# A decoder layer on one core: gate and keys of unit 7 moved behind the first scores, and the first norm moved ahead of unit 1's gate on VectorE

**Profiler page.** How to read it: one execution, slowest core, us unless ns; L and a number is a source line. 1 busy time by engine, 2 the same in 40 slices (tenths; PEclk the granted TensorE clock), 3 DMA queues, 4 the chain that set the end, 5 groups by cost and what they waited for, 6 DMA issues and landing times.

```text
span 310.1 us, 7671 instructions
## 1 busy us (share of the span) xinstructions
PE 265.6 (86%) x2452; PEld 221.8 (72%) x2452; DVE 236.6 (76%) x693; ACT 180.5 (58%) x448; POOL 192.7 (62%) x198
## 2 busy tenths in 40 slices
PE   4998859999999999999999968769877998999700
PEld 3453546878888788887888858669776888998700
DVE  4995088899899999999999895465876864768840
ACT  4654745284566746666465624447547757798810
POOL 4306953765848798997989877554416433364671
PEclk9999998999999999999999996979999999999975
DMA  5970020020201802010000011847437778887110
GB/s 166 353 300 34 2 68 0 3 70 0 70 2 38 320 21 78 26 36 25 13 11 28 2 34 47 223 121 192 136 106 206 206 199 228 269 245 217 39 32 1
DMA packets 20791, 32.31 MB, mean 104 GB/s; under 512 B 3758, under 2 KB 10242, under 8 KB 20624
## 3 DMA queue, kind: packets, MB, share of 16 engines
q1 hardware_dynamic: 17984, 27.40, 29.5%
q0 software_dynamic: 2400, 4.30, 4.0%
q10 hardware_dynamic: 368, 0.11, 0.2%
HBM read 26.97 MB, written 5.28 MB: 104 GB/s over the span
## 4 chain that ended last, share of the span: by engine, by line
PE 53%; DVE 19%; issue 7%; POOL 6%; ACT 5%; SPq 4%; DMA 3%; POOLq 1%; ACTq 0%
PE ps L434 17%; PE ps L543 6%; PE ps L528 5%; PE ps L423 5%; PE ps L376 4%; PE ps L447 4%; PE ps L398 3%; DMA late<-in_w1b 3%; POOL E L1247 2%; DVE E L932 2%; PE ps L479 2%; POOL expert_lists L1317 2%; DVE rsd L1160 2%; DVE late L878 2%; DVE mx L926 1%
## 5 line engine op out<-in xcount | busy, mean ns | idle before, releaser
L1247 POOL TENSOR_TENSOR E<-E,re 128x1024 f32<-128x1024 f32 x31 | 73.4, 2367 | 24.2 <-DVE re L942 23.7
L434 PE MATMUL ps<-E,cst 128*128 128x128 f32 x512 | 67.9, 287 | 7.5 <-DVE re L942 3.9
L434 PEld LDWEIGHTS ps<-E,cst 128*128 128x128 f32 x512 | 61.8, 198 | 15.8 <-ACT E L651 9.5
L1347 POOL DMA_INDIRECT out<-ot,xr x39 | 38.6, 990 | 39.3 <-ACT ot L800 32.5
L543 PE MATMUL ps<-sz,late 128*128 x312 | 43.6, 284 | 7.0 <-DVE rsd L1160 5.9
L528 PE MATMUL ps<-xrT,late 128*128 128x128 f32 x312 | 43.2, 282 | 4.0 <-DMA late<-in_w1b 2.6
L543 PEld LDWEIGHTS ps<-sz,late 128*128 128x128 f32 x312 | 38.7, 195 | 9.6 <-issue 9.6
L790 ACT ACTIVATE late<-ps,late 128x128 f32<-128x128 f32 x156 | 44.4, 380 | 0.0
L528 PEld LDWEIGHTS ps<-xrT,late 128*128 128x128 f32 x312 | 38.6, 195 | 6.1 <-DMA late<-in_w1b 5.9
L1317 POOL DMA_INDIRECT expert_lists<-x,idx x32 | 32.1, 1003 | 16.5 <-issue 8.7
L926 DVE TENSOR_REDUCE mx<-ps 128x128 f32<-128x1024 f32 x32 | 38.6, 1206 | 4.9 <-PE ps L423 3.9
(11 more groups left out here) (188 smaller groups left out, 425.2 us busy)
## 6 DMA issues: line engine op xcount, KB each, us to landing
late<-in_w1b SPq DMA_DIRECT2D x39, 322.0 KB, 3.7
xr<-expert_lists SPq DMA_DIRECT2D x39, 65.0 KB, 2.7
E<-in_x_t SPq DMA_DIRECT2D x8, 256.0 KB, 6.6
qbd<-in_ctx_t SPq DMA_DIRECT2D x8, 256.0 KB, 6.7
xk<-in_x_tok SPq DMA_DIRECT2D x8, 256.0 KB, 3.2
ct_in<-in_ctx_t SPq DMA_DIRECT2D x8, 256.0 KB, 3.1
sz<-in_w SPq DMA_DIRECT2D x1, 2048.0 KB, 9.7
out<-ot,xr POOLq DMA_INDIRECT x39, 3.1
```

The costliest lines, as they stand in the source:

```text
L434: last = mm(SM, ident, E[:, j, h, :], start=(h == 0), stop=(h == H - 1))
L1247: G.tensor_tensor(E[:, j, :, :], E[:, j, :, :], re[:, j % 2, :].unsqueeze(1).to_broadcast([P, H, P]), ALU.mult).then_inc(S["attn_ready"], 1)
L1347: G.indirect_dma_start(out=out, out_offset=bass.IndirectOffsetOnAxis(ap=xr[:, t % NR, P + 1:ROW].bitcast(U32), axis=0), in_=ot[:, t % NO, ...
```

**Timings so far.**

| | before |
|---|---|
| median of 3 runs | 310.88 us (310.78 to 311.73) |
| the profiled execution | 311.95 us, span 310.1 us |
| busy: TensorE, VectorE, ScalarE, GpSimd | 86%, 76%, 58%, 62% |
| VectorE: `early_gate(0)`, `early_gate(1)` | 20.06 to 22.56 us |
| TensorE: mix(0) | 21.65 to 23.60 us |
| VectorE: first norm of unit 0, L969 to L917 | 25.27 to 27.48 us |
| TensorE: queries(0) / gates(7) and keys(7) / mix(1) | 32.83 / 33.36 to 36.53 / 36.37 us |
| ScalarE: silu of one gate, copy of one unit's keys, variance L658 | 1.02, 0.59, 0.30 us |
| TensorE: head sum L434, scores L423 in the pipeline | 2.05, 1.15 us |

**Computes.**

```python
xc = xc * 0 + 1
...
out = y * jax.nn.silu(z) @ W_out.T
...
x = _layernorm(x + _L0_attn_ref(x, ...), axis=-1)
# cross-attention, 8 heads of 16; the softmax runs over the heads (axis=1)
scores = jnp.einsum('bhqd,bhkd->bhqk', q, k) / jnp.sqrt(jnp.float32(dh))
attn = jax.nn.softmax(scores, axis=1)
x = _layernorm(x + _L0_xattn_ref(x, ctx_1024, ctx_1024, ...), axis=-1)
# top-1 routing over 8 experts, 128 -> 512 -> 128, gelu
x = _layernorm(x + _L0_ffn_ref(x, ...), axis=-1)
```

**Patch.** On TensorE, gates(7) and keys(7) move from behind queries(0) to behind the first half of scores(0), in `unit(-1)`. They now write to banks 6 and 7 (gate) and 4 (keys) instead of 2, 3 and 7, with waits for those banks. The first scores wait for 7 gates and 1 set of keys instead of 8 of each; the first head sum waits for all 8. On VectorE, `early_gate(1)` moves from ahead of the router's weights to behind the first norm and `router_kept`, and two constant tables, split off as `position_tables`, go behind it. ScalarE's and GpSimd's order is the same.

```diff
+        def gate_banks(u):
+            return ps[:, 2 * (u % 2):2 * (u % 2) + 2, :] if u < UN - 1 else ps[:, 6:8, :]
+        def key_bank(u):
+            return ps[:, 4 + 3 * (u % 2), :] if u < UN - 1 else ps[:, 4, :]
...
             def gates(u):
...
+                if u == UN - 1:
+                    pe.wait_ge(S["k_copied"], UN - 2)
+                    pe.wait_ge(S["qbd_ready"], 1)
                 for c in range(2):
-                    last = mm(ps[:, 2 * (u % 2) + c, :], wz[:, c * P:(c + 1) * P], xt[:, u, :], start=True, stop=True)
+                    last = mm(gate_banks(u)[:, c, :], wz[:, c * P:(c + 1) * P], xt[:, u, :], start=True, stop=True)
...
             def keys(u):
...
-                at_least(pe, S["k_copied"], u - 1)
-                mm(ps[:, 4 + 3 * (u % 2), :], wqkvo[:, 1, :], ck[:, u, :], start=True, stop=True).then_inc(S["k_ready"], 1)
+                at_least(pe, S["k_copied"], u - 1 if u < UN - 1 else u)
+                mm(key_bank(u), wqkvo[:, 1, :], ck[:, u, :], start=True, stop=True).then_inc(S["k_ready"], 1)
...
             def queries(u):
...
                     if u == 0:
                         pe.wait_ge(S["wr_kept"], 1)
+                    else:
+                        at_least(pe, S["z_gated"], UN)
...
             def scores(u, k):
...
                     if u == 0:
-                        pe.wait_ge(S["k_copied"], UN)
-                        pe.wait_ge(S["z_gated"], UN)
+                        pe.wait_ge(S["k_copied"], 1)
+                        pe.wait_ge(S["z_gated"], UN - 1)
...
             def head_sum(u, j):
...
+                    if u == 0:
+                        pe.wait_ge(S["z_gated"], UN)
+                        pe.wait_ge(S["k_copied"], UN)
...
             def unit(a):                      # TensorE
                 context(a - 1, 3)
                 queries(a + 1)
-                if a == -1:
-                    gates(UN - 1)
-                    keys(UN - 1)
...
                 scores(a + 1, 0)
+                if a == -1:
+                    gates(UN - 1)
+                    keys(UN - 1)
...
             def router():                     # VectorE
...
                 V.tensor_scalar(g8[:, 0:16], wgs[:, :], g8[:, 18:19], None, ALU.mult).then_inc(S["router_norm"], 1)
+
+            def position_tables():
+
                 dve.wait_ge(S["consts_in"], 16)
                 link(V.tensor_scalar(base_b[:, :], rank, float(-CAP // P), float(NE * CAP // P), ALU.mult, ALU.add))
                 link(V.tensor_copy(before[:, :], before_f))
...
             def unit(a):                      # VectorE
                 if a == -2:
                     early_gate(0)
-                    early_gate(1)
                     router()
                 inverse(a, 1)
                 ln2(a - 1)
                 best_rank(a - 2)
                 ln1(a + 2)
                 if a == -2:
                     router_kept()
+                    early_gate(1)
+                    position_tables()
```

More of the change, by code:

```diff
@@ L639, in gate @@
                 act.wait_ge(S["z_ready"], u + 1)
-                A(sz[:, u, :, :], ps[:, 2 * (u % 2):2 * (u % 2) + 2, :], ACT.Silu).then_inc(S["z_gated"], 1)
+                A(sz[:, u, :, :], gate_banks(u), ACT.Silu).then_inc(S["z_gated"], 1)
             def copy_keys(u):
                 act.wait_ge(S["k_ready"], u + 1)
-                A(kt[:, u, :], ps[:, 4 + 3 * (u % 2), :], ACT.Identity).then_inc(S["k_copied"], 1)
+                A(kt[:, u, :], key_bank(u), ACT.Identity).then_inc(S["k_copied"], 1)
             def exps(u, j):
```

**Forecast.** From 20 to 44 us a single chain across engines bounds the kernel, with TensorE nearly full behind it. Normalization 3.3 us late, less the moved gates and keys, leaves the first exponential 2.2 late: 313.0 us, range 311.3 to 314.6.

**After the run.** The kernel now needs 1.1% more time.

The changed kernel is slower by about 1%: 315.23 us median of 6 runs (312.46 to 316.32) against 311.31 us of the kernel before (6 runs, 309.43 to 313.21). The ratio is 1.0108, 95% interval 1.0065 to 1.0151, so 2.0 to 4.7 us more. The ratios in this document leave out slow executions and are not the quotients of the medians beside them. The prediction had the sign and the wait on GpSimd; the time is 0.6 us above the top of its range.

What follows compares the result with a forecast made beforehand.

Steps and rivals of the forecast that it cites:

- the sign: Whole kernel: the change makes it slower, chance 0.81, against 0.12 for the same and 0.07 for faster.
- the wait on GpSimd: Before the first normalization: gate(2) waits for early_gate(1) and holds back the norm's power; normalization 3.3 us late.
- The earlier norm on VectorE: First norm on VectorE: starts some 1.6 us earlier, as early_gate(1) and the tables no longer precede it.
- TensorE's gate and keys behind the first scores: Between first queries and mix(1): gates(7) and keys(7), 2.6 us, move into TensorE's 3.61 us idle behind the first scores.
- The clock: Loss behind TensorE's 3.61 us idle (head sum 2.71, not 2.05) probably goes; longer idle before the queries brings a similar one.

**Why the prediction was right in direction and too low in time.**

Main cause: the change puts VectorE's gate of unit 1 behind the first norm, and GpSimd, whose gate of unit 2 waits for it, stands still until 28.71 us instead of 22.64; the first norm's power, the GpSimd operation that makes the norm's factors, sits behind that gate in GpSimd's order. The normalization of unit 0 starts at 32.53 us instead of 29.26. In the 4.45 us that TensorE then idles its clock falls to 1.2 GHz as well, which costs 2.8 us more than the clock cost before; with that idle time filled by products that nothing reads, the kernel takes 311.59 us although the wait is still there. With GpSimd's gate of unit 2 merely put behind the power, the same change takes 308.88 us against 311.84 before, ratio 0.9928 (0.9893 to 0.9962). VectorE's reordering alone takes 315.67 us (ratio 1.0132); TensorE's alone takes 308.95 us (0.9910).

The delay is in one stretch, from the normalization of unit 0 to the start of mix(2), behind which TensorE is full. Times are us in one execution of each kernel; the clock is read from slices of 1 us:

| kernel | normalization | mix(2) | between | clock fell near | median, us |
|---|---|---|---|---|---|
| before | 29.26 | 52.93 | 23.67 | 45.3 | 311.31 beside the changed kernel, 311.84 beside the others |
| changed | 32.53 | 57.79 | 25.26 | 31.8 and 48.9 | 315.23 |
| changed, power ahead of GpSimd's gate(2) | 30.27 | 51.13 | 20.86 | not | 308.88 |
| VectorE's part alone | 32.17 | 58.11 | 25.94 | 33.5 and 50.5 | 315.67 |
| TensorE's part alone | 29.24 | 51.70 | 22.46 | 43.7 | 308.95 |
| changed, idle time filled | 32.27 | 53.13 | 20.86 | not | 311.59 |

- GpSimd's wait: the prediction said that the gate of unit 2 would hold the power back, with the normalization near 32.5 us, 3.3 late. Right, 32.53 and 3.27. Some 0.3 of the 3.27 is a later start of this one execution: with VectorE's part alone and with the idle time filled, the same wait made the normalization 2.91 and 3.01 late, and the first norm on VectorE began 0.36 and 0.27 earlier there.
- The earlier norm on VectorE: the prediction expected it some 1.6 us earlier. It began at 23.86 instead of 25.27, 1.41 earlier (1.77 and 1.68 in the two kernels just named), but its variance on ScalarE at 27.28 instead of 27.51 (26.91 and 27.00). ScalarE reaches it only behind the copy of unit 5's keys, which ends then. So VectorE's part had 0.2 to 0.6 us to gain there, and its wait cost some 3. Even with GpSimd's power put ahead of the gate, the whole change takes 308.88 us and TensorE's part alone 308.95: no gain of VectorE's part is to be seen.
- TensorE's gate and keys behind the first scores: the prediction took 2.6 us out of the way to the first scores and had unit 7's silu, key copy and table load come back in front of the first exponential. Right: with TensorE's part alone the first scores came 2.59 us earlier (35.65 against 38.24) and the first exponential 1.20 earlier.
- The clock: this is the step that failed. The prediction said that the loss behind the idle time before the first head sum would probably go and that a similar one would come before the queries; in its sum the two cancel, at net nothing. The first half did not hold, and the second was too small. Filling the idle time shows what the clock costs the changed kernel: 25.26 us from normalization to mix(2) against 20.86, so 4.40 us. Before it cost 1.60 (head sum 2.71 instead of 2.05, second scores 2.09 instead of 1.15). So the clock added 2.8 us. The loss at the first head sum stayed (3.62 us instead of 2.05, so 1.57), and the new one, from the normalization to the first exponential, was 2.82 (15.36 against 12.54 us): the turn (the transposition of the normalized rows), the queries and mix(1) ran there at the low clock and took 0.46, 0.94 and 1.67 us longer, in part beside other work.
- The account at mix(2): 3.27 for the wait, less 1.2 for TensorE's move, plus 2.8 for the clock, is 4.87; measured 4.86. At the end the spans differ by 4.4 and the medians by 3.9, and the ratio stands for 3.4 us. With the clock at net nothing the same account gives 2.07, close to the 2.1 forecast (313.0 against the 310.88 then known): that term is the miss.

The Trainium skill, "TensorE: Matmul & The Clock Gate", section "Part 1: The HAM clock gate", has the default state as throttled, with activity releasing it. The trace agrees: 0.50 in 32 to 40 us behind the idle time, and 1.00 there when products that nothing reads filled it.

Open: in the two kernels that gained, 1.7 and 2.6 us of the gain came behind the last score maximum (it started 1.8 and 1.2 us earlier, the spans are 3.5 and 3.8 shorter). The cause was not sought. It may be no more than scatter of single executions: from the last score maximum to the first residual of the experts the six traces take 26.4 to 28.5 us, and the four of them that have the same code there already cover that range. Nor do the two parts add up to the whole: at mix(2) VectorE's part alone is 5.18 us late and TensorE's alone 1.23 early, together 3.95, the whole 4.86. Of the 0.91 between, 0.36 is the later start, and some 0.5 is by estimate a larger loss to the clock (4.40 against 3.87 with VectorE's part alone, which is 25.94 less the 22.07 that the kernel before takes without its 1.60).

**What to carry to other kernels.**

Before an operation is moved later, look for every semaphore count that it feeds, on engines that the change doesn't touch too: an in-order engine that waits for it holds back everything queued behind, here a power of 1.06 us on the critical path. Before one is moved earlier, look at what its consumer stands behind: the norm gained 1.41 us and its consumer 0.23. And price new idle time of TensorE with the slower products behind it: here they cost 2.8 us, on top of a wait of 3.3. A loss that is expected to go has to be shown to go: here the one at the head sum stayed, at 1.57 us against 1.60.

**What the runs showed of the hardware.**

- The same idle time did not always cost the clock. In front of the first head sum TensorE idled 2.41 us in three kernels: the head sum then took 2.05 us when the power stood ahead of GpSimd's gate, 3.09 with TensorE's part alone, and 3.62 in the changed kernel. The instructions of TensorE and their order are the same in all three. What decides it is not settled here. The same page and section of the Trainium skill says that one kernel shows different numbers of slow products from run to run, which fits, but no run here repeats one kernel's trace; the six runs of the changed kernel differ in their mean granted clock, 0.945 to 0.956.
- Products that nothing reads paid for themselves in the changed kernel: seven of them, 6.3 us of TensorE time in otherwise idle stretches, took the changed kernel from a ratio of 1.0108 to 0.9999.
- VectorE's 8x16 scaling took 1.10 us beside GpSimd's gate in the kernel before (22.83 us) and 0.22 in the changed kernel, where GpSimd stood still (21.78 us). The other four runs agree: 1.10 with TensorE's part alone, where the gate ran, and 0.22 in the three in which GpSimd stood still.
